# Linear attention's gates at the head of the expert blocks, kept in the input rows' place

### Which function is being tuned?

```python
xn = _layernorm(x)
q, k, v = split(xn @ qw + qb), split(xn @ kw + kb), split(xn @ vw + vb)
g = sigmoid(split(xn @ gw + gb))                    # the gates: 1024 x 512 per batch entry
q = elu(apply_rope(q)) + 1.0
k = elu(apply_rope(k)) + 1.0
kv = einsum('bhncd,bhnce->bhnde', kc, vc)           # chunks of 64 tokens
scum, zcum = cumsum(kv), cumsum(kc.sum(axis=3))
num = einsum('bhncd,bhnde->bhnce', qc, scum)
den = einsum('bhncd,bhnd->bhnc', qc, zcum)[..., None] + 1e-06
s = (gc * (num / den)) @ ow + ob
```

### What does the change do?

The gate weight and its bias are loaded first of the five, and the weight is split during routing (ScalarE after the second group of shared-expert results, VectorE ahead of the token list). The 8 gate groups are computed at the head of the expert blocks: three ahead of the first turn of gathered rows, two ahead of the first expert's up product, three ahead of the loop. The first two down products wait for all gates. The gates are written over the input rows `m.x`; in linear attention each tile of the input is loaded again once the gates in its place are used.

```diff
@@ routing: sync, scalar, vector
+            sp.dma_start(m.gate_bias[:, :], m.d["gbT"]).then_inc(m.la_gate_loaded, 16)
             for s, a in enumerate("gqkvo"):
                 sp.dma_start(m.la_parts[:, s + 1].rearrange("p (c n) -> p c n", n=D),
-                             m.d[a + "0"].rearrange("(c p) n -> p c n", p=P)).then_inc(m.la_loaded, 16)
+                             m.d[a + "0"].rearrange("(c p) n -> p c n", p=P)
+                             ).then_inc(m.la_loaded if s else m.la_gate_loaded, 16)
...
                 results(n)
+                if n == 1:
+                    act.wait_ge(m.la_gate_loaded, 32)
+                    act.activation(m.la_half(0, 0), m.la_parts[:, 1], ACT.Copy, scale=WS).then_inc(m.la_gate_hi, 1)
...
+            dve.wait_ge(m.la_gate_hi, 1)
+            dve.scalar_tensor_tensor(m.la_half(0, 1), m.la_parts[:, 1], WS, m.la_half(0, 0), ALU.mult,
+                                     ALU.subtract).then_inc(m.la_gate_lo, 1)
             dve.wait_ge(listed, 1)
@@ experts: scalar
-        beside = {} if further else {1 + 2 * s: s for s in range(LA_WEIGHTS)}
+        beside = {} if further else {1 + 2 * s: s for s in range(1, LA_WEIGHTS)}
+        GATES = 0 if further else NT * DC
...
+            def gate(n):
+                t, c = n // DC, n % DC
+                act.wait_ge(gate_mm, n + 1)
+                act.activation(m.x[:, t * 4:(t + 1) * 4, c * P:(c + 1) * P],
+                               m.bank[:, DOWN + n % 4, :].rearrange("p (j t) -> p j t", t=P), ACT.Sigmoid,
+                               bias=m.gate_bias[:, c:c + 1], scale=1.0 / (XS * WS)).then_inc(gate_sig, 1)
             split(0)
+            for k in range(0, min(GATES, 3)):
+                gate(k)
             evacuate(0)
             split(1)
+            for k in range(3, min(GATES, 5)):
+                gate(k)
             evacuate(1)
             relu_of(0)
             high(0)
+            for k in range(5, GATES):
+                gate(k)
@@ experts: tensor
             def down(i):
                 pe.wait_ge(lo_done, i + 1)
+                if i < 2 and GATES:
+                    pe.wait_ge(gate_sig, GATES)
...
+            def gate(n):
+                t, c = n // DC, n % DC
+                if n == 0:
+                    pe.wait_ge(m.la_gate_lo, 1)
+                if n >= 4:
+                    pe.wait_ge(gate_sig, n - 3)
+                tok = slice(t * TT, (t + 1) * TT)
+                for k in range(DC):
+                    at = slice(k * D + c * P, k * D + (c + 1) * P)
+                    mm = split_product(pe, m.bank[:, DOWN + n % 4, :], m.la_half(0, 0)[:, at], m.la_half(0, 1)[:, at],
+                                       m.xh[:, k, tok], m.xl[:, k, tok], k == 0, k == DC - 1)
+                mm.then_inc(gate_mm, 1)
+            for k in range(0, min(GATES, 3)):
+                gate(k)
             turn(0)
+            for k in range(3, min(GATES, 5)):
+                gate(k)
             up(0)
             turn(1)
+            for k in range(5, GATES):
+                gate(k)
@@ linear_attention: sync, gpsimd
-            sp.dma_start(cols[:, :], m.d["gbT"]).then_inc(loaded, 16)
...
+            def reload_x(j):
+                sp.wait_ge(gated, j + 1)
+                sp.dma_start(m.x[:, j, :], m.d["x"][j * P:(j + 1) * P]).then_inc(m.x_loaded[j], 16)
             for s in range(SIDES):
...
+                if s % 2 and s > 1:
+                    reload_x(s // 2 - 1)
+            reload_x(NB - 1)
...
+                pool.wait_ge(m.x_loaded[j], 32)
                 pool.tensor_tensor(m.x[:, j, :], m.x[:, j, :], s[:, j % 2, :], ALU.add).then_inc(x_added, 1)
@@ linear_attention: scalar, vector, tensor
             act.wait_ge(loaded, 16 * LOADS)
-            for n in range(NT * DC):
-                t, c = n // DC, n % DC
-                act.wait_ge(g_mm, n + 1)
-                act.activation(gT[:, c, t * TT:(t + 1) * TT], m.bank[:, gate_bank(n), :], ACT.Sigmoid,
-                               bias=cols[:, c:c + 1], scale=1.0 / (XS * WS)).then_inc(g_sig, 1)
-                if n == 1:
-                    exps(0)
+            exps(0)
...
                 dve.tensor_tensor(ag[:, :, :], m.bank[:, QT_BANK, :].rearrange("p (c t) -> p c t", c=DC),
-                                  gT[:, :, j * P:(j + 1) * P], ALU.mult).then_inc(gated, 1)
+                                  m.x[:, j, :].rearrange("p (c t) -> p c t", c=DC), ALU.mult).then_inc(gated, 1)
...
             project(0, range(3))
-            for n in range(NT * DC):
...
             for j in range(NB):
                 if j + 1 < NB:
                     project(j + 1, (0, 1))
-                if j == 0:
-
-                    pe.wait_ge(g_sig, NT * DC)
                 turn_q(j)
```

More of the change, by code:

```diff
@@ L597, in experts @@
         y_done, stored = [sem(f"y_done{i}") for i in range(BT)], [sem(f"stored{i}") for i in range(2)]
-        beside = {} if further else {1 + 2 * s: s for s in range(LA_WEIGHTS)}
+        beside = {} if further else {1 + 2 * s: s for s in range(1, LA_WEIGHTS)}
+        gate_mm, gate_sig = sem("gate_mm"), sem("gate_sig")
         side_hi, side_lo = sem("side_hi"), sem("side_lo")
@@ L701, in side_high @@
             def side_high(s):
-                act.wait_ge(m.la_loaded, 16 * LA_WEIGHTS)
-                if s:
-                    act.wait_ge(side_lo, s)
+                act.wait_ge(m.la_loaded, 16 * (LA_WEIGHTS - 1))
+                if s > 1:
+                    act.wait_ge(side_lo, s - 1)
                 act.activation(m.la_half(s, 0), m.la_parts[:, s + 1], ACT.Copy, scale=WS).then_inc(side_hi, 1)
+            def gate(n):
[4 more added lines that the diff above has]
+                               bias=m.gate_bias[:, c:c + 1], scale=1.0 / (XS * WS)).then_inc(gate_sig, 1)
             split(0)
+            for k in range(0, min(GATES, 3)):
+                gate(k)
             evacuate(0)
             split(1)
+            for k in range(3, min(GATES, 5)):
+                gate(k)
             evacuate(1)
@@ L753, in side_low @@
             def side_low(s):
-                dve.wait_ge(side_hi, s + 1)
+                dve.wait_ge(side_hi, s)
                 dve.scalar_tensor_tensor(m.la_half(s, 1), m.la_parts[:, s + 1], WS, m.la_half(s, 0), ALU.mult,
@@ L883, in linear_attention @@
         rows = sb("rows", [P, 4, D])
-        cols = sb("cols", [P, DC])
         cos = sb("cos", [P, NB, HALF])
@@ L896, in linear_attention @@
         aol = sb("aol", [P, 2, DC, P], F16)
-        gT = sb("gT", [P, DC, T])
         parts = sb("parts", [P, 2 * K, D])
@@ L908, in linear_attention @@
         sig_done, silu_done = m.sem("la_sig_done"), m.sem("la_silu_done")
-        g_mm, g_sig = m.sem("la_g_mm"), m.sem("la_g_sig")
         proj_qk, proj_v = m.sem("la_proj_qk"), m.sem("la_proj_v")
@@ L922, in linear_attention @@
         SIDES = 4 * PIECES
-        GATE_BANKS = 8 - NUM
-        gate_bank = lambda n: NUM + n % GATE_BANKS
-        LOADS = 4 + 1 + 2 + 1
+        LOADS = 4 + 2 + 1
         block = ctx.enter_context(nc.Block())
@@ L1026, in sigmoid @@
                 act.activation(silu[:, j % 2, :], m.acc[:, j, :], ACT.Sigmoid).then_inc(sig_done, 1)
-                act.activation(ahead[:, j:j + 1], cols[:, 0:1], ACT.Exp)
+                act.activation(ahead[:, j:j + 1], m.gate_bias[:, 0:1], ACT.Exp)
             act.wait_ge(loaded, 16 * LOADS)
-            for n in range(NT * DC):
-                t, c = n // DC, n % DC
-                act.wait_ge(g_mm, n + 1)
-                act.activation(gT[:, c, t * TT:(t + 1) * TT], m.bank[:, gate_bank(n), :], ACT.Sigmoid,
-                               bias=cols[:, c:c + 1], scale=1.0 / (XS * WS)).then_inc(g_sig, 1)
-                if n == 1:
-                    exps(0)
+            exps(0)
             for j in range(NB):
@@ L1905, in program @@
             m.la_loaded = m.sem("la_w_loaded")
+            m.la_gate_loaded, m.la_gate_hi, m.la_gate_lo = (m.sem("la_gate_" + n) for n in ("loaded", "hi", "lo"))
+            m.gate_bias = sb("gate_bias", [P, DC], F32, first)
             m.slots = sb("slots", [P, NJ, K], U32, first)
```

### What does the profiler show before the change?

One profiled execution on the slowest core, in us unless ns is written; L12 is line 12 of the kernel. 1 busy time (PEld: TensorE's weight loads), 2 busy tenths in 40 slices (PEclk: granted clock), 3 DMA queues, 4 the chain that ended last, 5 costly groups with the idle time before them and its releaser, 6 DMA issues. The chain is left out here.

```text
span 724.5 us, 11521 instructions; the slowest of 8 cores (715.4 to 724.5 us)
## 1 busy us (share of the span) xinstructions
PE 566.8 (78%) x4397; PEld 353.6 (49%) x4397; DVE 506.3 (70%) x744; ACT 340.0 (47%) x448; POOL 274.0 (38%) x223
## 2 busy tenths in 40 slices
PE   0599659999999999588989898670690617869996
PEld 0477347776776777333545454440470314424443
DVE  5599878999886888303499788863897656868413
ACT  1543238887775877204345444452500411145672
POOL 0243474334333320061158999963348311100000
PEclk9999959999999999889999999975596778989998
DMA  7594089999999996263025444421961571010000
GB/s 237 156 307 161 16 210 274 288 320 319 325 323 314 319 320 227 90 160 148 1 90 170 143 146 144 147 92 44 321 246 35 79 81 29 2 61 2 4 2 31
DMA packets 46446, 115.57 MB, mean 160 GB/s; under 512 B 8091, under 2 KB 11803, under 8 KB 42000
## 3 DMA queue, kind: packets, MB, share of 16 engines
q1 hardware_dynamic: 37424, 89.12, 40.4%
q0 software_dynamic: 8960, 25.63, 11.9%
HBM read 97.46 MB, written 20.48 MB: 163 GB/s over the span
## 5 line engine op out<-in xcount | busy, mean ns | idle before, releaser
L651 POOL DMA_INDIRECT ex_xg<-rows_scratch,m_tokens x64 | 75.0, 1172 | 114.2 <-PE bank L789 94.0
L728 DVE SCALAR_TENSOR_TENSOR ex_wl<-m_ex_stage,ex_wh 128x2048 f16<-128x2048 f32 x32 | 73.5, 2298 | 19.9 <-ACT ex_wh L672 19.9
L61 PE MATMUL bank<-ex_xT,ex_wh 128*128 128x256 f16 x256 | 70.9, 277 | 1.3 <-issue 0.8
L63 PE MATMUL bank<-ex_xT,ex_wl 128*128 128x256 f16 x256 | 70.9, 277 | 0.0
L62 PE MATMUL bank<-ex_xT,ex_wh 128*128 128x256 f16 x256 | 70.9, 277 | 0.0
L952 POOL DMA_INDIRECT la_parts<-y_scratch,m_slots x48 | 60.9, 1268 | 12.6 <-issue 12.1
L672 ACT ACTIVATE ex_wh<-m_ex_stage 128x2048 f16<-128x2048 f32 x32 | 60.9, 1902 | 3.6 <-PEq L230 3.6
L1632 DVE TENSOR_REDUCE m_mx<-bank 128x1 f32<-128x512 f32 (+2 forms) x96 | 48.1, 550 | 15.9 <-PE bank L1734 12.6
L1609 ACT ACTIVATE m_stage<-bank 128x1024 f32<-128x1024 f32 (+3 forms) x64 | 41.0, 650 | 20.8 <-PE bank L1753 13.5
L61 PE MATMUL bank<-ex_wh,ex_hh 128*128 128x512 f16 x128 | 48.5, 379 | 0.4 <-DVE ex_hl L744 0.4
L62 PE MATMUL bank<-ex_wl,ex_hh 128*128 128x512 f16 x128 | 48.5, 379 | 0.0
(11 more groups left out here) (284 smaller groups left out, 1509.7 us busy)
## 6 DMA issues: line engine op xcount, KB each, us to landing
m_ex_stage<-in_WE SPq DMA_DIRECT2D x34, 1024.0 KB, 10.8
y_scratch<-ex_y SPq DMA_DIRECT2D x32, 512.0 KB, 9.9
la_side<-in_w1T SPq DMA_DIRECT2D x8, 512.0 KB, 6.3
la_side<-in_w2T SPq DMA_DIRECT2D x8, 512.0 KB, 6.0
m_stage<-in_w1T SPq DMA_DIRECT2D x4, 1024.0 KB, 14.1
m_stage<-in_w2T SPq DMA_DIRECT2D x4, 1024.0 KB, 15.0
m_x<-in_x SPq DMA_DIRECT2D x8, 256.0 KB, 6.0
rows_scratch<-ln_xt SPq DMA_DIRECT2D x8, 256.0 KB, 2.2
```

Source lines behind the costliest of these rows:

```text
L61: pe.matmul(out, w_hi, x_hi, start=start, stop=False, **kw)
L63: return pe.matmul(out, w_lo, x_hi, start=False, stop=stop, **kw)
L651: pool.indirect_dma_start(xg[:, t % XR, :], None, m.rows_dram, bass.IndirectOffsetOnAxis(ap=m.tokens[:, at:at + 1], axis=0), **bound).then ...
L728: dve.scalar_tensor_tensor(wl[:, i % WR, :], stage[:, i % SR, :], WS, wh[:, i % WR, :], ALU.mult, ALU.subtract).then_inc(w_lo, 1)
```

### How long did it take before?

| | before |
|---|---|
| time, median of 3 (us) | 724.68 (723.01 to 737.31) |
| profiled execution: time, span of its slowest core (us) | 726.29, 724.5 |
| spans of the 8 cores (us) | 715.4 to 724.5 |
| TensorE matmul busy | 566.8 us, 78% |
| VectorE busy | 506.3 us, 70% |
| ScalarE busy | 340.0 us, 47% |
| GpSimd busy | 274.0 us, 38% |
| DMA moved | 115.57 MB, mean 160 GB/s |

### What happened to the run time?

About level: a run takes 0.46% less time than it did.

The kernel after takes 723.70 us, the one before 727.35 us (medians of 22 executions each, measured side by side); the ratio is 0.9954, 95% interval 0.9935 to 0.9972. That is a gain of 3.3 us (0.46% of 727.35), small but clear of noise.

What follows compares the result with a forecast made beforehand. TensorE was taken to set the pace from the head of the expert blocks until linear attention. About +10 us at the head and -9 us in linear attention sum to nearly nothing: 725 us predicted, range 715 to 733 us.

Steps and rivals of the forecast that it cites:

- +10 us at the head: Head of the expert blocks: five exposed gates (12.5 us) and the weight split (1.5 us), less 3 to 4 us of clock.
- -9 us in linear attention: Start of linear attention: without its gate stage it comes at about 341 instead of 350 us, not the 20 us removed.
- the gates' work passes through to the end of the blocks: Expert blocks until linear attention: TensorE sets the pace, so what the change adds there, about +10 us, moves the rest.
- the first three gates fit into the wait for gathered rows: Head of the expert blocks: three gates (7.5 us) fit into TensorE's wait there; the other five (12.5 us) are exposed.
- TensorE, busy with gates, would keep its full clock: Head of the expert blocks: TensorE should not drop to the half clock seen at 100 to 102 us.
- 3 to 4 us back by the clock: Head of the expert blocks: estimated time regained because TensorE, busy with gates, avoids the half clock.
- the split of the gate weight delays the token list: Ahead of the token list: VectorE's new split of the gate weight costs about 1.5 us.
- those loads stay: Start of linear attention: VectorE still waits for bias, angle and mask loads until 327.8 us, mapping q and k until 339.1.
- a projection at the half clock: Linear attention: a projection meeting the half clock after an idle stretch could take some of the 9 us; no size given.
- the reloads cost nothing: Linear attention: reloads of input rows (2 MB over 120 us) land a tile ahead of their use and cost nothing.
- the forecast's +1: Whole kernel: +10 us at the head and -9 us in linear attention, called nearly nothing.

### Why was the prediction wrong in its sum?

The main cause of the measured 3.3 us: the gates and the earlier split of their weight cost less at the head of the expert blocks than the gates did in linear attention. There, over eight cores, the way from GpSimd's first instruction of the stage to the first turned (transposed) q fell from 38.3 to 26.6 us, by 11.7 us. At the head the blocks ended 8.9 us later. Two kernels bear the two terms out. With the gates left out at the head, the blocks ended 8.1 us earlier and the kernel took 717.0 us against 723.7 us; linear attention kept its gain (26.8 us). With the gates computed in both places, the one execution that can be compared took 8.8 us more than the kernel before run beside it, and 11 to 12 us of the path of linear attention came back (37.6 and 38.4 us on the two cores that can be compared). Eight groups of 2.6 us, 20.7 us of TensorE at full clock, cost about 12 us in the old place because they ran partly beside loads and VectorE's steps, and with the split about 9 us in the new one, because they run partly in the wait for gathered rows and partly where the half clock had been (granted clock from 88 to 112 us, on average: 0.64 to 0.72 before, by core, 0.86 to 1.00 after).

The forecast was +10 us at the head and -9 us in linear attention, "nearly nothing", 725 us, which is the time before; measured is a gain of 3.3 us. The range of 715 to 733 us and "within 2%" held, but a gain that is clear of noise was not forecast.

- **That the gates' work passes through to the end of the blocks, about +10 us: right at the head, 1 us too much at the end.** The first expert's result came 10.0 us later on average, of which 9.1 us go with the gates, as leaving them out shows. The end of the blocks came 8.9 us later. The missing 1.1 us was given back inside the blocks, whose pace the forecast took as TensorE's alone: before, four cores ran 1.4 to 2.5 us over TensorE's 184.8 us, with 10.7 to 24.4 us of ScalarE's waits for stores of results; after, all cores ran at 184.8 us; with the gates left out at the head it was 185.8 us on average again. That late transfers are the second limit is argued from these waits, not shown by a run that changes only them. In this trace core 6 moved 312 GB/s in the blocks at a DMA share of 0.97 (145 to 165 us). The Trainium skill, "DMA: Bandwidth & Descriptors", Specifications, puts the limit of one core on its memory at about 358 GB/s, half of what a memory stack gives to two cores; 312 GB/s is 87% of it. Over short stretches the trace goes above that figure: at 336 to 338 us cores 0, 2 and 6 moved 389, 386 and 400 GB/s.
- **That the first three gates fit into the wait for gathered rows: right.** The wait fell from 10.0 to 13.0 us, by core, to between 0.2 and 5.1 us.
- **That TensorE, busy with gates, would keep its full clock: wrong on three cores.** Cores 0, 2 and 6 waited 2.8 to 5.1 us for the second half of the rows, then showed a granted clock of 0.50 (1.2 GHz) at 102 to 104 us; their first result came at 125.6 to 126.3 us, that of cores 1, 3, 4 and 7 at 119.9 to 121.0 us. They include the two slowest by span (6 and 2, 721.1 and 720.0 us). The forecast's 3 to 4 us back by the clock are not measured by themselves. With a fourth gate in that wait the half clock vanished on these three, and yet the kernel was no faster, since later stages took the 2 us won back. The Trainium skill, "TensorE: Matmul & The Clock Gate", Part 1, says that the array's clock is gated by how busy it has lately been, at half rate after idling; the trace agrees, with core 6 idle at 98 to 100 us and at 0.50 at 102 to 104 us, though core 5 waited 3.8 us and stayed at 1.00.
- **That the split of the gate weight delays the token list by about 1.5 us: right.** It came 1.2 us later (85.8 to 87.0 us).
- **That linear attention gains 9 us: the step that failed, by size.** The forecast said "those loads stay" and put the first turned q at 341 us where it had been 350 us, read from one core. The mechanism was right, the term was too small: measured are 11.7 us. Of it 10.1 us are the wait behind the gates, between VectorE's start on the first mapped q and k and the copy of the turned q (12.4 us before, 2.3 us after), where the forecast had all of its 9 us. The other 1.5 us are an earlier start of that mapping, which the forecast put at nothing (25.9 us after the stage's first instruction before, 24.4 us after). On four of the eight cores before, the first biased q and k came 7 to 9 us after that instruction, on the four others, among them the one read, 17 to 19 us; after, 9 to 16 us. On average they came only 0.4 us earlier (13.0 and 12.5 us): what counted is that the late ones were less late, as the early ones waited for GpSimd's part of the next step anyway (cores 0, 4 and 6 for 6.9 to 8.2 us). Why they were less late is open: keeping the small load of the bias in front did not settle it.
- **That a projection at the half clock could take some of it: it happened, and cost nothing net.** The second turned q came 15.1 us behind the first (before 13.4), the third 17.2 us behind the second (before 19.1): 32.3 us instead of 32.5.
- **That the reloads cost nothing: right, as far as shown.** Without them the kernel took 723.06 us in the one execution that can be compared, and from the token list to the last addition to the input rows its marks lie within 0.6 us of the kernel after.

With the two sizes put right, +8.9 and -11.7, the sum is about -3, as measured. Of the distance to the forecast's +1 the larger part, 2.7 us, is linear attention's, and 1.1 us the head's.

### What carries over to other kernels?

Work that moves between stages costs, in each place, what is exposed there, not its busy time: here 20.7 us of matmuls cost about 12 us in one place and about 9 us, the split of their weight included, in the other, and only the difference shows. When two such terms nearly cancel, read each on all cores, since a wait that one core shows (18 us for loads) may be absent on half of the others. In a stage where TensorE and the transfers are both near full, a microsecond won on one side may come back as a wait on the other.

### What did the runs show of the hardware beyond that?

- Eight cores with the same program differ by stage in one execution: in the kernel before, the first work that needs the loads of linear attention began 7 to 9 us after the stage's start on four cores and 17 to 19 us on four others, one of each two neighbours being early and the other late. Three microseconds in which the early one (core 4) moved 286 GB/s, the late one (core 5) moved 74 GB/s with its DMA engines busy 60% of the time (314 to 317 us of each core's own time). That the one holds up the other isn't tested.
- With the gates at the head the waits for stores were 11 us in sum over eight cores in the kernel after and 32 us in the kernel without reloads, which is the same up to there; without gates at the head they were 71 us (before) and 70 us (gates left out). With four gates ahead of the first turned rows, which made the head 2 us shorter, they were 100 us and the blocks took up to 190.7 us. That the transfers' lead makes the difference is argued from these numbers, not shown by a run.
- TensorE waits of 2.8, 3.2 and 5.1 us (cores 6, 0 and 2) and of 2.3 us (core 1 with four gates ahead of the first turned rows) were followed by the half clock, at 102 to 104 us; on core 6, which resumed at 100.7 us, the clock was still 1.00 at 98 to 100 us and 0.88 on average at 100 to 102 us. Waits of 3.8 us (core 5) and 1.9 us (core 1) weren't followed by it.
